# Convolution block with attention: the sum x2 made by ScalarE and accumulating DMAs, projections and shifts made once and split in SBUF

### What does this kernel compute?

```python
B, Cin, Cout, H, W = (32, 64, 64, 56, 56)
...
h = bin_conv3x3(x, w_a, stride=1); h = batch_norm(h, gamma_a, beta_a)
h = bin_conv3x3(h, w_b, stride=1); h = batch_norm(h, gamma_b, beta_b)
x = x + h                                       # x2, 32 x 64 x 3136
...
q = einsum('oc,bcn->bon', Wq, xf) + bq          # 8 channels
k = einsum('oc,bcn->bon', Wk, xf) + bk          # 8 channels
v = einsum('oc,bcn->bon', Wv, xf) + bv          # 64 channels
att = softmax(einsum('bcn,bcm->bnm', q, k), axis=-1)
out = gamma * einsum('bcm,bnm->bcn', v, att) + x
```

### What was edited?

Four things are changed. The next pair's x2 is now the f16 convolution output times its scale, written into the buffer by ACT (7 operations, at steps 1 to 31), and then x is added to it in the buffer by two accumulating DMAs that POOL issues; DVE's 7 operations per pair and SP's loads of x are gone (the first pair keeps DVE). A unit task takes one turn instead of three, with no subtracting matmuls; ACT copies its PSUM result twice, once as the bf16 high part and once as f32 into SBUF. POOL subtracts the high part from the f32 copy, ACT rounds the rest to the middle part, and POOL subtracts again for the low part. Shifts go the same way. The steps at which tasks, stores of the parts and their loads happen are moved.

```diff
-X2_STEPS = [27, 29, 31, 33, 35, 37, 39]
-UNIT_STEPS = [(45, 48, 51), (60, 63, 65)]
-PARTS_STEP = 70
+X2_STEPS = [1, 3, 9, 11, 13, 15, 31]
+X2_BEHIND = [(0, 10, 0, 4), (1, 8, 4, 7)]
+UNIT_STEPS = [58, 83]
 V_STEPS = [42, 67, 92, 117, 142, 167, 192]
-SHIFT_STEPS = [(-16, -13, -11), (7, 9, 11), (33, 36, 38), (53, 56, 58), (83, 86, 88), (108, 111, 113), (133, 136, 138)]
+SHIFT_STEPS = [-16, 7, 33, 53, 83, 108, 133]
+UNIT_MID, UNIT_OUT = 6, 13
+SHIFT_MID, SHIFT_OUT = 5, 9
+PARTS_STEP = UNIT_STEPS[-1] + UNIT_OUT + 2
 SPLITS = 3
+UNIT_BEHIND = [(1, 2, 5, 9), (1, 3, 5, 9)]
+SHIFT_BEHIND = [(1, 6, 4, 6), (0, 0, 3, 5), (0, 1, 4, 6), (0, 2, 1, 3), (0, 3, 4, 6), (0, 4, 4, 6), (0, 5, 4, 6)]
...
-            def load(p, c):
-                s = parity(p)
-                sl = slice(c * CW, (c + 1) * CW)
-                sp.wait_ge(out_done[s], 16 * CHUNKS * (p // 2) + 16 * (c + 1))
-                sp.dma_start(xbuf[:, s, sl], x[row_of(nxt(p, 2)), :, sl]).then_inc(x_in[s], 16)
...
+            def unit_part(p, g, second):
+                n = group_rows(g)
+                if not second:
+                    pool.wait_ge(misc_taken, taken("unit", p, g))
+                    nc.gpsimd.tensor_tensor(unit_rest[0:n, :], unit_rest[0:n, :], parts[0][0:n, :], ALU.subtract)\
+                        .then_inc(unit_less_high, 1)
+                else:
+                    pool.wait_ge(unit_less_high, at(p, 2, g + 1))
+                    pool.wait_ge(unit_mid, at(p, 2, g + 1))
+                    nc.gpsimd.tensor_tensor(parts[2][0:n, :], unit_rest[0:n, :], parts[1][0:n, :], ALU.subtract)\
+                        .then_inc(unit_low, 1)
+            def shift_part(p, c, second):
+                k = shift_rows(c)
+                if not second:
+                    pool.wait_ge(misc_taken, taken("shift", p, c))
+                    nc.gpsimd.tensor_tensor(shift_rest[0:k, :], shift_rest[0:k, :], shift[0:k, 0, :], ALU.subtract)\
+                        .then_inc(shift_less_high, 1)
+                else:
+                    pool.wait_ge(shift_less_high, at(p, CHUNKS, c + 1))
+                    pool.wait_ge(shift_mid, at(p, CHUNKS, c + 1))
+                    nc.gpsimd.tensor_tensor(shift[0:k, 2, :], shift_rest[0:k, :], shift[0:k, 1, :], ALU.subtract)\
+                        .then_inc(shift_low, 1)
+            def add_x(p, i, lo, hi):
+                sl = slice(lo * CW, hi * CW)
+                pool.wait_ge(conv_scaled, CHUNKS * (p - 1) + hi)
+                if i > 0 or p > 1:
+                    pool.wait_ge(x2_in, 16 * (2 * (p - 1) + i))
+                nc.gpsimd.dma_start(xbuf[:, parity(p), sl], x[row_of(p), :, sl], accum_op=ALU.add).then_inc(x2_in, 16)
...
+                        for i, (chunk, behind, lo, hi) in enumerate(X2_BEHIND):
+                            if (c, n) == (chunk, behind) and prep:
+                                add_x(nxt(p, 1), i, lo, hi)
+                        for g, (d, chunk, once, twice) in enumerate(UNIT_BEHIND):
+                            if (c, n) in ((chunk, once), (chunk, twice)) and p + d < PAIRS:
+                                unit_part(nxt(p, d), g, n == twice)
+                        for k, (d, chunk, once, twice) in enumerate(SHIFT_BEHIND):
+                            if (c, n) in ((chunk, once), (chunk, twice)) and p + d < PAIRS:
+                                shift_part(nxt(p, d), k, n == twice)
...
-            def task(kind, p, n, part):
...
+            def wait_x2(p, chunks):
+                if is_first(p):
+                    pe.wait_ge(x2_ready, chunks)
+                else:
+                    pe.wait_ge(x2_in, 16 * (2 * (p - 1) + (1 if chunks <= X2_BEHIND[0][3] else 2)))
+            def task(kind, p, n):
                 par = parity(p)
-                misc = task_bank(kind, p, n, part)
-                free(kind, p, n, part)
+                misc = task_bank(kind, p, n)
+                free(kind, p, n)
                 if kind == "unit":
                     lo, hi = GROUPS[n]
-                    rows = group_rows(n)
-                    pe.wait_ge(x2_ready, at(p, CHUNKS, hi))
+                    wait_x2(p, hi)
                     for i, c in enumerate(range(lo, hi)):
                         m = nc.tensor.matmul(misc[32 * i:32 * i + 32, 0:CW], wqk[:, 0:32], xbuf[:, par, c * CW:(c + 1) * CW],
-                                             start=True, stop=(part == 0))
-                    if part > 0:
-                        pe.wait_ge(misc_taken, taken("unit", p, n, part - 1))
-                        pe.wait_ge(minus_ready, 1)
-                    for t in range(part):
-                        m = nc.tensor.matmul(misc[0:rows, 0:CW], minus[0:rows, 0:rows], parts[t][0:rows, :],
-                                             start=False, stop=(t == part - 1))
+                                             start=True, stop=True)
                     m.then_inc(unit_ready, 1)
...
                 elif kind == "shift":
                     k = 2 * (SHIFT_BLOCKS[n] - shift_first(n))
                     pe.wait_ge(neg_ready, at(p, CHUNKS, n + 1))
-                    m = nc.tensor.matmul(misc[0:k, 0:128], neg[:, 0:k], ident[:, :], start=True, stop=(part == 0))
-                    if part > 0:
-                        pe.wait_ge(misc_taken, taken("shift", p, n, part - 1))
-                    for t in range(part):
-                        m = nc.tensor.matmul(misc[0:k, 0:128], minus[0:k, 0:k], shift[0:k, t, :],
-                                             start=False, stop=(t == part - 1))
-                    m.then_inc(turned, 1)
+                    nc.tensor.matmul(misc[0:k, 0:128], neg[:, 0:k], ident[:, :], start=True, stop=True).then_inc(turned, 1)
...
-            def take_unit(p, g, t):
+            def take_unit(p, g):
                 n = group_rows(g)
-                act.wait_ge(unit_ready, at(p, SPLITS * len(GROUPS), SPLITS * g + t + 1))
-                if t == 0 and (g > 0 or not is_first(p)):
+                misc = task_bank("unit", p, g)
+                act.wait_ge(unit_ready, at(p, 2, g + 1))
+                if g > 0 or not is_first(p):
                     act.wait_ge(parts_out, at(p, 96, 48 * g))
-                misc = task_bank("unit", p, g, t)
-                nc.scalar.activation(parts[t][0:n, :], misc[0:n, 0:CW], ACT.Identity, bias=S("qk_bias")[0:n], scale=1.0)\
+                    act.wait_ge(unit_low, at(p, 2, g))
+                nc.scalar.activation(parts[0][0:n, :], misc[0:n, 0:CW], ACT.Identity, bias=S("qk_bias")[0:n], scale=1.0)
+                nc.scalar.activation(unit_rest[0:n, :], misc[0:n, 0:CW], ACT.Identity, bias=S("qk_bias")[0:n], scale=1.0)\
                     .then_inc(misc_taken, 1)
+            def mid_unit(p, g):
+                n = group_rows(g)
+                act.wait_ge(unit_less_high, at(p, 2, g + 1))
+                nc.scalar.activation(parts[1][0:n, :], unit_rest[0:n, :], ACT.Copy).then_inc(unit_mid, 1)
...
-            def take_shift(p, n, t):
-                k = 2 * (SHIFT_BLOCKS[n] - shift_first(n))
-                act.wait_ge(turned, at(p, SPLITS * CHUNKS, SPLITS * n + t + 1))
-                if t == 0 and (n > 0 or not is_first(p)):
+            def take_shift(p, n):
+                k = shift_rows(n)
+                misc = task_bank("shift", p, n)
+                act.wait_ge(turned, at(p, CHUNKS, n + 1))
+                if n > 0 or not is_first(p):
                     act.wait_ge(shift_out, at(p, 32 * CHUNKS, 32 * n))
-                misc = task_bank("shift", p, n, t)
-                nc.scalar.activation(shift[0:k, t, :], misc[0:k, 0:128], ACT.Copy).then_inc(misc_taken, 1)
+                    act.wait_ge(shift_low, at(p, CHUNKS, n))
+                nc.scalar.activation(shift[0:k, 0, :], misc[0:k, 0:128], ACT.Copy)
+                nc.scalar.activation(shift_rest[0:k, :], misc[0:k, 0:128], ACT.Copy).then_inc(misc_taken, 1)
+            def mid_shift(p, n):
+                k = shift_rows(n)
+                act.wait_ge(shift_less_high, at(p, CHUNKS, n + 1))
+                nc.scalar.activation(shift[0:k, 1, :], shift_rest[0:k, :], ACT.Copy).then_inc(shift_mid, 1)
+            def scale_conv(p, c):
+                sl = slice(c * CW, (c + 1) * CW)
+                act.wait_ge(conv_back, 16 * p)
+                if p > 1:
+                    act.wait_ge(out_done[parity(p)], 16 * CHUNKS * (p // 2 - 1) + 16 * (c + 1))
+                nc.scalar.activation(xbuf[:, parity(p), sl], conv_in[:, sl], ACT.Copy, scale=S("scale_b")).then_inc(conv_scaled, 1)
...
-            def add_norm(p, c):
-                dve.wait_ge(x_in[parity(p)], x_in_of(p))
+            def first_x2(c):
+                dve.wait_ge(x_in[0], 16 * (PAIRS // 2 + 1))
                 sl = slice(c * CW, (c + 1) * CW)
-                xs = xbuf[:, parity(p), sl]
-                if is_first(p):
-                    src = conv[:, 0, sl]
-                else:
-                    dve.wait_ge(conv_back, at(p, 16))
```

(131 more changed lines are left out.)

9 lines of the change are left out of this document (4 added, 5 removed).

### What did one profiled run look like?

One profiled execution on the slowest core, in us unless ns is written; L12 is line 12 of the kernel. 1 busy time (PEld: TensorE's weight loads), 2 busy tenths in 40 slices (PEclk: granted clock), 3 DMA queues, 4 the chain that ended last, 5 costly groups with the idle time before them and its releaser, 6 DMA issues.

```text
span 4828.8 us, 126623 instructions
## 1 busy us (share of the span) xinstructions
PE 4552.8 (94%) x54552; PEld 1737.3 (36%) x54552; DVE 3561.1 (74%) x3905; ACT 3137.4 (65%) x3810; POOL 3560.0 (74%) x1698
## 2 busy tenths in 40 slices
PE   7877999999999999999999999999999999999999
PEld 5552333333333333333333333333333333333333
DVE  3558777878777777777777777777777777777783
ACT  7863666656666665666666565666666665666665
POOL 0005787878788787878878787778878787887887
PEclk9986999999999999999999999999999999999999
DMA  8650101011010101011010101101010101101000
GB/s 263 177 154 11 40 22 41 23 30 31 25 36 20 41 20 41 20 29 32 20 41 22 39 22 31 32 24 38 20 41 20 40 21 29 32 20 29 16 16 17
DMA packets 182510, 195.87 MB, mean 41 GB/s; under 512 B 96224, under 2 KB 171328, under 8 KB 179648
## 3 DMA queue, kind: packets, MB, share of 16 engines
q1 hardware_dynamic: 181952, 187.78, 15.6%
HBM read 110.64 MB, written 49.99 MB: 33 GB/s over the span
## 4 chain that ended last, share of the span: by engine, by line
PE 70%; DVE 12%; ACT 7%; issue 6%; DMA 4%; POOL 0%; SPq 0%; ACTq 0%; POOLq 0%; DVEq 0%
PE bank L685 32%; PE ring L653 11%; PE ring L640 10%; PE ring L668 9%; DVE maxes L940 7%; ACT big L832 3%; DMA xbuf<-in_x 2%; DVE xbuf L933 2%; PE ring L616 2%; PE ring L622 2%; PE ring L601 2%; DVE sums L967 1%; DVE xbuf L972 1%; ACT qk L739 1%; ACT values L739 1%
## 5 line engine op out<-in xcount | busy, mean ns | idle before, releaser
L940 DVE TENSOR_REDUCE maxes<-ring 128x2 f32<-128x896 f32 x2800 | 3021.1, 1090 | 976.8 <-PE ring L653 886.6
L536 POOL TENSOR_TENSOR sums<-sums,big 128x896 f32<-128x896 f32 x1568 | 3309.6, 2111 | 183.0 <-ACT big L832 63.6
L832 ACT ACTIVATE big<-ring 128x896 f32<-128x896 f32 (+1 forms) x2800 | 2564.2, 916 | 713.2 <-PE ring L668 675.6
L685 PE MATMUL bank<-big,values 64*64 64x448 f32 x22400 | 2585.9, 536 | 13.0 <-DVE sums L962 13.0
L653 PE MATMUL ring<-qk 48*64 48x448 bf16 x11200 | 1049.8, 366 | 94.8 <-DVE maxes L940 63.2
L668 PE MATMUL ring<-qk 51*64 51x448 bf16 x11200 | 1030.2, 358 | 61.6 <-DVE maxes L940 49.3
L685 PEld LDWEIGHTS bank<-big,values 64*64 64x64 f32 x22400 | 802.3, 134 | 231.2 <-DVE sums L962 35.2
L536 POOL TENSOR_TENSOR sums<-big 128x896 f32<-128x896 f32 x112 | 233.9, 2088 | 741.9 <-ACT big L832 741.9
L653 PEld LDWEIGHTS ring<-qk 48*64 48x64 bf16 x11200 | 319.3, 104 | 1010.9 <-ACT big L832 872.5
L668 PEld LDWEIGHTS ring<-qk 51*64 51x64 bf16 x11200 | 320.3, 104 | 861.9 <-DVE maxes L940 447.0
L640 PE MATMUL ring<-big,ones 128*32 128x448 f32 x4032 | 466.6, 562 | 0.0
(11 more groups left out here) (83 smaller groups left out, 1596.7 us busy)
## 6 DMA issues: line engine op xcount, KB each, us to landing
xbuf<-in_x SPq DMA_DIRECT2D x18, 1568.0 KB, 11.4
big<-inverse_rows SPq DMA_DIRECT2D x224, 112.0 KB, 2.9
out<-xbuf SPq DMA_DIRECT2D x112, 224.0 KB, 2.0
xbuf<-in_x SPq DMA_DIRECT2D x98, 224.0 KB, 2.5
conv_rows<-big SPq DMA_DIRECT2D x16, 784.0 KB, 5.6
big<-conv_rows SPq DMA_DIRECT2D x15, 784.0 KB, 4.3
qk<-part_rows SPq DMA_DIRECT2D x96, 98.0 KB
sums<-sums SPq DMA_DIRECT2D x22, 413.2 KB, 4.1
```

Of the source, the lines that this page charges most:

```text
L536: nc.gpsimd.tensor_tensor(acc, sl[0] if n == 0 else acc, sl[-1], ALU.add).then_inc(pool_added, 1)
L685: m = nc.tensor.matmul(banks[h][CH * b:CH * b + CH, 0:CW], v[parity(p)][keys, j, CH * b:CH * b + CH], probs[keys, j, b, :], start=(j == 0) ...
L832: nc.scalar.activation(slot(j, rows), ring[slot_of("score", p, s)][0:rows, :, 0:CW], ACT.Exp).then_inc(exp_done, 1)
L940: nc.vector.tensor_reduce(maxes[0:rows, :, j, c], ring[slot][0:rows, :, 0:CW], AX, ALU.max).then_inc(reduced, 1)
```

### How fast was the old version?

| what | us |
|---|---|
| time, median of 3 | 4831.68 (4823.97 to 4832.94) |
| profiled execution | 4830.72 |
| its span | 4828.8 |
| PE busy | 4552.8 (94%) |
| DVE busy | 3561.1 (74%) |
| POOL busy | 3560.0 (74%) |
| ACT busy | 3137.4 (65%) |

### Did it help?

The kernel now needs 3.2% less time.

The changed kernel takes 4673.62 us (median of 4 runs, 4672.50 to 4675.44), against 4831.77 before (4823.97 to 4832.94): the ratio is 0.9676, with a 95% interval of 0.966 to 0.9693. That is 158 us faster. The forecast was 4560 us, with 4470 as its lowest and 4660 as its highest bound, so the kernel is faster as forecast, but slower than the range.

A forecast was written before the change was run, and what follows sets the result against it. PE was taken to bound attention; 19 + 8.4 - 7 - 3.5 = 17 us per pair over some 15.5 pairs gave 264 us, and a little more at the first pair's units: 4560 us, range 4470 to 4660.

The forecast's parts named there:

- PE sets the pace: Attention's plain chunk: PE busy 36.58 of 36.80 us, so its work and stalls there count in full.
- Two shift turns: Two of three shift turns per chunk leave PE: 1.2 us for the two, 8.4 per pair.
- The excess of the x2 and unit chunks over plain ones: Two long chunks stand 16.9 us over two plain ones, plus about 2 in the chunk before: 19 per pair.
- ACT's added operations: Each stalls PE beyond a step's free quarter microsecond: 0.35 us per scaling or shift, 1 per unit, 7 per pair.
- The two unit turns: Two of six unit turns stay on PE per pair, costing 3 to 4 us together.
- slack in its order: POOL's added 12 us a pair, against 5 us free in each of 7 chunks, stays off the path.
- The rival that was named for a slower end: POOL stalls on DMA issues and ACT waits, stopping z and ring: 3 us a chunk, about 4900 us; slower 0.04.
- The sum: Per pair 19 + 8.4 - 7 - 3.5 = 17 us gained, over some 15.5 pairs 264.
- half a pair: The gain of 17 us per pair was counted over some 15.5 pairs.
- the first pair's units: A little more gain was to come at the first pair's units, beyond the 264 us.

The follow-up runs named there:

- the x2 part alone: Kernel before with ACT's scalings and two accumulating DMAs per pair for x2, units and shifts as before: 4691.11 us against 4829.48, ratio 0.9708.
- a delay of POOL: Kernel before with four extra POOL subtractions (4.1 us) behind the 5th sum of each chunk, on unused tiles: 4897.65 us against 4835.74, ratio 1.0124.

### Why the kernel got faster, and why by less than was forecast

Main cause of the gain: x2 off DVE. With the x2 part alone the kernel takes 4691.1 us, 138 us less than the 4829.5 before. Before, seven DVE operations of 1.57 us on average per pair held up the three PSUM buffers that PE fills in turn. ACT's scalings, which replaced them, cost some 1 us per pair with the x2 part alone and 0.5 in the whole change, and no engine waited for the accumulating DMAs.

Main cause of the miss: units and shifts, made once and split by ACT and POOL, saved some 213 us, but gave about 195 of them back, most of it on DVE. (The 213 are an estimate: these 195, worked out below, and the 18 us by which the whole change is faster than its x2 part alone.) POOL's subtractions for the shifts stand behind early sums of a chunk and wait there for ACT (449 us in all). The sums behind them, late by that, then run into DVE's two operations that scale a chunk's output and add it to x2, which each have two operands in SBUF. These wait for the sum that is running, and went from 683 to 1396 ns and from 705 to 1511 ns; PE stops for the difference. With the subtractions moved behind later sums, and not one operation taken away, the kernel takes 4544.7 us instead of 4673.6. With one sum less on POOL besides, both operations are at their old length (697 and 705 ns), and the time is 4559.7 us, 114 less than 4673.6, although PE has 81 us more to do (0.72 us a chunk): 114 + 81 = 195 us. Some 165 of it are what the two operations grew by. The rest is of the size of two waits beside them, exponentials for late sums (23 us) and PE for late shifts (15 us); no run separates these.

Point by point:

- "PE sets the pace, and its work and stalls there count in full." Right: in a plain chunk the turns taken from PE came off the time in full, and the stalls added by DVE went onto it in full. Two shift turns were priced at 1.2 us a chunk and give 1.22 (steps of 1.73 and 1.85 us became 1.15 and 1.20).
- The excess of the x2 and unit chunks over plain ones was put at 19 us per pair, which is right: the step lengths give 18.9 (13.3 in the chunk with x2, 5.8 in the next, 0.1 less in the one before).
- ACT's added operations were to stall PE for about 7 us per pair, by what was over the quarter of a microsecond that a step leaves ACT. Wrong in size: the seven scalings together cost about 0.5 us, since a step of 1.37 us is followed by one of 0.98; the second copies and the roundings of the shifts show no longer step at all. The two unit turns cost 3.4 us with their copies, where turns and stalls had 5 to 6. In all some 6.5 us per pair of cost were forecast that did not come. The two steps together take 2.35 us, as two plain ones do (1.21 and 1.14): a late exponential is caught up in the next step.
- That POOL, with some 12 us of added work a pair against 5 us free in each of 7 chunks, has slack in its order and stays off the path: this is the step that failed. The 12 us were right, and the free time was counted, but not where it stood: it was one gap at the start of each chunk (4.3 us in a plain one), and DVE's two operations with two SBUF operands stood in it. POOL's waits, not counted at all, were also larger than its work for the shifts (3.6 us per chunk against 0.8). This costs 12 us per pair: a pair takes 265.2 us, against 258.3 with the subtractions later and one sum less, and 5.0 of these 258.3 are PE's extra block.
- The rival that was named for a slower end, POOL's waits for ACT holding up the denominators (z) and with them the ring, had the right wait and the wrong victim. At z PE waited for POOL's sums for 6.5 us in the whole kernel; its wait for DVE at the score matmuls went from 49 to 169 us.
- The sum: 19 + 8.4 - 10.5 = 17 us per pair were forecast; 18.9 + 8.5 - 4 - 12 = 11.4 is what the terms measure, and a pair did go from 276.3 to 265.2 us on average. Two errors stand against each other here, and that is luck: 12 us that were put at nothing, and 6.5 us of ACT's and the unit turns' cost that did not come. Over 15 pairs the difference is some 90 us. The rest of the 114 us by which the forecast missed is at the ends: attention's first z task is 4 us later than before, and from the last pair's first z task to the end the kernel takes 5 us longer, where some 8 us of gain were forecast for half a pair and about as much for the first pair's units.

### What carries over to other kernels?

An engine's free time has a place in the schedule, and something on another engine may be living in it: before work moves to GpSimd, look up in the timeline which VectorE operations with two SBUF operands run while GpSimd is idle. Put an operation that waits for another engine behind as much of the engine's own work as its deadline allows. If the load goes down and the wait goes up by the same amount, the wait sets the phase, and its position, not the load, has to change.

### What had not been expected

- ACT's extra 0.66 us operations between exponentials, on an engine that seemed to have only 0.25 us free per step, cost PE about 0.07 us each in the whole change. With the x2 part alone, where shift turns stand in the same steps, it was 0.15.
- A DVE operation that meets a running POOL sum ends at the earliest 0.48 us after it, less than the 0.68 us that it takes alone. POOL pays too: the sums that start while such a DVE operation runs, 224 of 1680 in the changed kernel, take 2.34 us in the median, against 2.09 for those that meet none.
- The same contention was in the kernel before: its x2 operations took 667 ns at the least and 2006 in the median, and a delay of POOL changed their mean to 1463 ns. With x2 moved for all pairs but the first, the seven that are left run before POOL's sums begin and take 681 ns on average.
- Two accumulating DMAs of 896 and 672 KB per pair landed in 7.8 and 8.3 us, and nothing waited for them; their issues took POOL 0.87 to 0.89 us each, but for a few of 0.91 to 1.02.
